# Image tower on one core: reordered engine queues, other PSUM banks, the second norm on GpSimd, and patch steps split while the pipeline fills

## The edit

The lists of TensorE, VectorE and ScalarE are put in another order. The two halves of `mix_values` for an image now stand together at the start of the slot after its scores, where before the first half was in the slot of the scores. The steps are given other PSUM banks (MIX is gone, CW is new), and the waits that guard each bank follow. The products of `weigh` go from three to two. From the first full slot on, GpSimd writes `xhat2`, which VectorE wrote. In the filling lists, slots up to the tenth do three of the five patch steps of the next image after `scores`, and the remaining two at the start of the next slot.

```diff
+HEAD = 3
...
-        M0, E0, MIX, CX, CY, CZ = 0, 2, 4, 5, 6, 7
+        M0, E0, CX, CY, CZ, CW = 0, 2, 4, 5, 6, 7
...
+                if b.i + ADDED >= MAXED:
+                    normalise2(b)
+
+            def normalise2(b):
+                pool.wait_ge(rstd2_done, b.i + 1)
+                pool.wait_ge(turned2, b.i)
+                for t in range(2):
+                    last = nc.gpsimd.tensor_scalar(xhat2[:, t, :], h1[b.ring][:, t, :], mv2[:, t, 0:1], rstd2[:, t:t + 1],
+                                                   ALU.subtract, ALU.mult)
+                last.then_inc(norm2_done, 1)
...
-            def patches(b):
+            def patches(b, first=0, end=STEPS):
+                if first == 0:
+                    wait_patches(b)
+                for s in range(first, end):
+                    last = nc.tensor.matmul(ps[:, CY, 0:N * N], w_tok[0:KROWS, s, :], cols[b.ring % 2][:, :, s, :],
+                                            start=(s == 0), stop=(s == STEPS - 1))
+                if end == STEPS:
+                    last.then_inc(patches_done, 1)
+
+            def wait_patches(b):
                 pe.wait_ge(gathered[b.ring % 2], GATHER_DMAS * b.use(2))
                 if b.has(1):
-                    pe.wait_ge(h0_ready, b.i)
-                last_qk = b.back(PROJECTED + 1 - PATCHED)
-                if last_qk.exists():
+                    pe.wait_ge(h0t_ready, b.i)
+                last_out, last_qk = b.back(ENDING + 1 - PATCHED), b.back(PROJECTED + 1 - PATCHED)
+                if last_out.exists():
+                    pe.wait_ge(h2_ready, last_out.i + 1)
+                elif last_qk.exists():
                     pe.wait_ge(lo_ready, last_qk.i + 1)
-                for s in range(STEPS):
-                    last = nc.tensor.matmul(ps[:, CX, 0:N * N], w_tok[0:KROWS, s, :], cols[b.ring % 2][:, :, s, :],
-                                            start=(s == 0), stop=(s == STEPS - 1))
-                last.then_inc(patches_done, 1)
...
+                ended, added = b.back(ENDING - TURNED), b.back(ADDED + 1 - TURNED)
+                if ended.exists():
+                    pe.wait_ge(mixed_t_ready, ended.i + 1)
+                elif added.exists():
+                    pe.wait_ge(x2t_ready, added.i + 1)
+                nc.tensor.matmul(ps[0:T, CW, 0:SP], zt[:, 0:T], x1t[:, :], start=True, stop=True)
...
-                nc.tensor.matmul(ps[:, CY, 0:T], xhat[:, 0, :], att[:, 0:T], start=True, stop=True)
-                nc.tensor.matmul(ps[:, CY, T:SP], xhat[:, 0, :], att[:, T:SP], start=True, stop=False)
-                nc.tensor.matmul(ps[:, CY, T:SP], xhat[:, 1, :], att[:, SP:SP + T],
+                nc.tensor.matmul(ps[:, CZ, 0:SP], xhat[:, 0, :], att[:, 0:SP], start=True, stop=False)
+                nc.tensor.matmul(ps[:, CZ, T:SP], xhat[:, 1, :], att[:, SP:SP + T],
                                  start=False, stop=True).then_inc(u_done, 1)
...
             def mix_values(b, g):
                 if g == 0:
-                    routed = b.back(ROUTED - MIXING)
-                    if routed.ring % BATCH == 0 and routed.exists():
-                        pe.wait_ge(log_ready, batch_of(routed))
                     pe.wait_ge(v_ready, b.i + 1)
-                    if b.has(1):
-                        pe.wait_ge(mix_ready, b.i)
+                    last_added = b.back(ADDED + 1 - ENDING)
+                    if last_added.exists():
+                        pe.wait_ge(x2t_ready, last_added.i + 1)
+                    elif b.has(1):
+                        pe.wait_ge(mixed_t_ready, b.i)
                 pe.wait_ge(exp_done, 8 * b.i + 4 * g + 4)
                 for kt in range(2):
                     for j in range(4):
                         c = 4 * g + 2 * kt + j % 2
-                        last = nc.tensor.matmul(ps[32 * j:32 * j + 32, MIX, g * SP:(g + 1) * SP],
...
             def project_out(b):
                 pe.wait_ge(mixed_t_ready, b.i + 1)
                 pe.wait_ge(wo_copied, b.i + 1)
-                added = b.back(ADDED - ENDING)
-                if added.exists():
-                    pe.wait_ge(x2t_ready, added.i + 1)
-                for t in range(2):
-                    last = nc.tensor.matmul(ps[0:T, CZ, t * D:(t + 1) * D], mixed_t[:, t * T:(t + 1) * T],
+                projected = b.back(PROJECTED - ENDING)
+                if projected.exists():
+                    pe.wait_ge(lo_ready, projected.i + 1)
+                elif b.has(1):
+                    pe.wait_ge(h2_ready, b.i)
+                for t in range(2):
+                    last = nc.tensor.matmul(ps[0:T, CY, t * D:(t + 1) * D], mixed_t[:, t * T:(t + 1) * T],
                                             wo_in[b.ring % 4][:, :], start=True, stop=True)
...
                 plan = [
-                    (max_scores, maxed, 0), (key_scores, mixing, 0),
-                    (turn_top, topped), (turn_normed1, turned), (attend_out, added), (patches, patched),
-                    (project_z, turned), (mix_values, ending, 1),
-                    (max_scores, maxed, 1), (key_scores, mixing, 1),
-                    (turn_patches, patched), (scores, turned), (row_mix, ending), (route_hidden, routing),
-                    (max_scores, maxed, 2), (key_scores, mixing, 2),
-                    (turn_normed2, added), (project_v, topped), (route_logits, routing), (turn_mixed, ending),
-                    (weigh, turned), (mix_values, mixing, 0),
-                    (max_scores, maxed, 3), (key_scores, mixing, 3),
-                    (project_qk, projected), (project_out, ending),
+                    (mix_values, ending, 0), (mix_values, ending, 1), (key_scores, mixing, 0),
+                    (max_scores, maxed, 0), (turn_normed1, turned), (attend_out, added), (row_mix, ending),
+                    (project_z, turned), (patches, patched), (turn_mixed, ending), (max_scores, maxed, 1),
+                    (key_scores, mixing, 1), (turn_top, topped), (scores, turned), (turn_patches, patched),
+                    (max_scores, maxed, 2), (key_scores, mixing, 2), (project_qk, projected),
+                    (route_hidden, routing), (project_v, topped), (max_scores, maxed, 3), (key_scores, mixing, 3),
+                    (turn_normed2, added), (route_logits, routing), (weigh, turned), (project_out, ending),
                 ]
                 filling = [
-                    (patches, patched), (turn_normed1, turned), (attend_out, added), (turn_patches, patched),
-                    (project_z, turned), (route_hidden, routing), (scores, turned), (route_logits, routing),
+                    (patches, patched, HEAD if n.i <= PROJECTED else 0, STEPS), (attend_out, added),
+                    (turn_normed1, turned), (turn_patches, patched), (project_z, turned), (route_hidden, routing),
+                    (scores, turned), (patches, arriving, 0, HEAD), (route_logits, routing),
                     (project_qk, projected), (weigh, turned), (turn_normed2, added),
                 ]
                 for step, b, *which in filling if n.i < MAXED else plan:
...
-                plan = [(choose, choosing), (maximum, maxed, 0), (maximum, maxed, 1), (add_attention, added),
-                        (maximum, maxed, 2), (maximum, maxed, 3), (tokens, patched), (normalise2, added),
-                        (normalise, ending), (route_relu, routing), (mask_scores, turned), (route_bias, routing),
-                        (maximum, maxed, 4), (maximum, maxed, 5), (measure, patched),
-                        (maximum, maxed, 6), (maximum, maxed, 7),
-                        (split_top, maxed), (finish, ending), (low_halves, projected)]
+                plan = [
+                    (maximum, maxed, 0), (maximum, maxed, 1), (choose, choosing), (normalise, ending),
+                    (add_attention, added), (maximum, maxed, 2), (maximum, maxed, 3), (tokens, patched),
+                    (mask_scores, turned), (maximum, maxed, 4), (maximum, maxed, 5), (route_relu, routing),
+                    (measure, patched), (low_halves, projected), (maximum, maxed, 6), (maximum, maxed, 7),
+                    (route_bias, routing), (finish, ending), (split_top, maxed),
+                ]
                 if n.i < MAXED:
-                    plan = [(choose, choosing), (add_attention, added), (tokens, patched), (measure, patched), (route_relu, routing),
-                            (mask_scores, turned), (route_bias, routing), (normalise2, added), (low_halves, projected)]
+                    plan = [(choose, choosing), (add_attention, added), (tokens, patched), (measure, patched),
+                            (mask_scores, turned), (route_relu, routing), (route_bias, routing),
+                            (normalise2, added), (low_halves, projected)]
...
-                plan = [(exponent, mixing, 0), (exponent, mixing, 1), (keep_x1t, turned), (top_row, topped),
```

(101 more changed lines are left out.)

75 lines of the change are left out of this document (35 added, 40 removed).

## The computation

```python
# B=64, C=3, H=196, 14x14 patches of 14x14 pixels, HID=128, SEQ=197
patches = img.reshape(Bn, C, N_P, P, N_P, P)
patches = patches.transpose(0, 2, 4, 1, 3, 5).reshape(Bn, N_P * N_P, IN_DIM)
tokens = jnp.einsum('bsd,hd->bsh', patches, W) + b
out = jnp.concatenate([cls, tokens], axis=1) + pos
...
def step(state, kvq):
    k_t, v_t, q_t = kvq
    mem = jnp.einsum('bd,bde->be', q_t, state)
    new_state = DECAY * state + LR * jnp.einsum('bd,be->bde', k_t, v_t)
    return (new_state, mem)
final_state, mems = lax.scan(step, state0, (kT, vT, qT))
out = outputs @ Wo + bo
...
scores = jnp.einsum('bhqd,bhkd->bhqk', q, k) / jnp.sqrt(jnp.float32(D_K))
attn = jax.nn.softmax(scores, axis=-1)
out = jnp.einsum('bhqk,bhkd->bhqd', attn, v)
return out.transpose(0, 2, 1, 3).reshape(B, S, D_MODEL) @ wo
...
logits = jax.nn.relu(x.mean(axis=1) @ r_w1 + r_b1) @ r_w2 + r_b2
sel = jnp.argmax(jax.nn.softmax(logits, axis=-1), axis=-1)
...
h = _L0_tok_ref(x, ...)
h = h + _L0_attn_ref(_layernorm(h, axis=-1), ...)
h = h + _L0_ffn_ref(_layernorm(h, axis=-1), ...)
```

## Where the time went without the edit

| | |
|---|---|
| time, median of 3 | 851.34 us (851.13 to 852.95) |
| the profiled execution, time / span | 847.72 / 846.0 us |
| TensorE busy (matmul) | 790.8 us, 93% |
| TensorE weight loads | 653.0 us, 77% |
| VectorE busy | 602.5 us, 71% |
| ScalarE busy | 597.9 us, 71% |
| GpSimd busy | 310.6 us, 37% |
| granted TensorE clock, mean | 0.989 |

### Its profile

How to read it: one execution, slowest core, us unless ns; L and a number is a source line. 1 busy time by engine, 2 the same in 40 slices (tenths; PEclk the granted TensorE clock), 3 DMA queues, 4 the chain that set the end, 5 groups by cost and what they waited for, 6 DMA issues and landing times.

```text
span 846.0 us, 25937 instructions
## 1 busy us (share of the span) xinstructions
PE 790.8 (93%) x8624; PEld 653.0 (77%) x8624; DVE 602.5 (71%) x1956; ACT 597.9 (71%) x1364; POOL 310.6 (37%) x840
## 2 busy tenths in 40 slices
PE   3778899999999999999999999999999999998996
PEld 3666688888888888888888888888888878876774
DVE  3246777778777786878677777777777777777771
ACT  3556587777777877777787778777777777665664
POOL 1466442443344334433433343343434333431100
PEclk9899999999999999999999999999999999999998
DMA  5555645554545555455455544554455555323220
GB/s 141 149 147 157 197 144 163 155 151 140 170 144 150 147 168 161 130 155 163 146 147 161 161 142 144 169 154 141 145 162 157 146 151 154 98 67 119 95 90 20
DMA packets 138705, 120.55 MB, mean 142 GB/s; under 512 B 12606, under 2 KB 138446, under 8 KB 138574
## 3 DMA queue, kind: packets, MB, share of 16 engines
q1 hardware_dynamic: 136898, 118.34, 47.7%
q10 hardware_dynamic: 1676, 0.57, 0.4%
HBM read 30.99 MB, written 6.46 MB: 44 GB/s over the span
## 4 chain that ended last, share of the span: by engine, by line
PE 71%; DVE 14%; issue 7%; SPq 2%; POOL 2%; DMA 1%; ACT 1%; ACTq 1%; POOLq 1%; DVEq 0%
PE ps L425 11%; PE ps L592 11%; PE ps L543 9%; PE ps L515 4%; DVE top L814 4%; PE ps L569 4%; PE ps L530 3%; PE ps L574 3%; PE ps L624 3%; PE ps L474 3%; PE ps L516 2%; PE ps L484 2%; PE ps L450 2%; DVE mixed L840 2%; PE ps L557 2%
## 5 line engine op out<-in xcount | busy, mean ns | idle before, releaser
L814 DVE TENSOR_REDUCE top<-ps 99x2 f32<-99x394 f32 x512 | 265.6, 560 | 131.9 <-PE ps L543 131.9
L948 ACT ACTIVATE prob<-ps 99x396 f32<-99x396 f32 x512 | 227.2, 496 | 70.2 <-PE ps L574 69.6
L886 ACT ACTIVATE packed<-img 84x686 f32<-84x686 f32 x128 | 177.6, 1394 | 0.5 <-DMA img<-in_x 0.5
L425 PE MATMUL ps<-cols,w_tok 126*128 126x196 f32 x640 | 122.8, 339 | 3.1 <-DMA cols<-packed 2.8
L363 POOL TENSOR_TENSOR var<-mv,eps 99x2 f32<-99x2 f32 x64 | 12.6, 197 | 300.3 <-DVE mv L732 299.9
L543 PE MATMUL ps<-stack 64*99 64x198 f32 x1024 | 110.5, 294 | 7.4 <-DVE top L814 4.0
L569 PE MATMUL ps<-top_rows,pick_rows 64*99 64x198 f32 x1024 | 114.3, 254 | 1.7 <-ACT prob L948 1.5
L543 PEld LDWEIGHTS ps<-stack 64*99 64x99 f32 x1024 | 64.1, 161 | 65.3 <-issue 33.7
L574 PE MATMUL ps<-stack 64*99 64x198 f32 x1024 | 113.4, 252 | 0.0
L592 PE MATMUL ps<-prob,v_ones 99*32 99x198 f32 (+1 forms) x2048 | 112.6, 337 | 0.4 <-ACT prob L948 0.4
L425 PEld LDWEIGHTS ps<-cols,w_tok 126*128 126x128 f32 x640 | 109.0, 196 | 4.3 <-DMA cols<-packed 3.4
(11 more groups left out here) (149 smaller groups left out, 1564.7 us busy)
## 6 DMA issues: line engine op xcount, KB each, us to landing
stack<-qk SPq DMA_DIRECT2D x256, 198.0 KB, 2.5
img<-in_x SPq DMA_DIRECT2D x192, 150.1 KB
cols<-packed SPq DMA_DIRECT2D x128, 160.8 KB
cols<-packed SPq DMA_DIRECT2D x64, 128.6 KB
out<-h SPq DMA_DIRECT2D x64, 49.5 KB
out<-h SPq DMA_DIRECT2D x64, 49.0 KB
w_rows<-in_L_tok_W SPq DMA_DIRECT2D x1, 294.0 KB, 3.2
sets<-in_L_ffn_wo SPq DMA_DIRECT2D x3, 64.0 KB
```

The lines of the kernel that those rows point to most:

```text
L425: last = nc.tensor.matmul(ps[:, CX, 0:N * N], w_tok[0:KROWS, s, :], cols[b.ring % 2][:, :, s, :], start=(s == 0), stop=(s == STEPS - 1))
L814: nc.vector.tensor_reduce(top[:, c // 4, first:first + 2], columns, AX.X, ALU.max, negate=True).then_inc(m_read, 1)
L886: last = nc.scalar.activation(packed[b.ring % 2][:, first:end, :], img[b.ring % IMGS][:, :].rearrange("p (x w) -> p w x", w=P)[:, first:en ...
L948: nc.scalar.activation(prob[:, c, :], ps[0:T, E0 + c % 2, 0:CHUNK], ACT.Exp, scale=DK ** -0.5).then_inc(exp_done, 1)
```

## Measured

The kernel now needs 0.83% less time.

The changed kernel takes 844.63 us (median, 841.18 to 847.79), against 852.00 us (851.13 to 852.95) for the kernel before on the same chip: a ratio of 0.9917 (95% interval 0.9896 to 0.9938), 0.8% faster. The profiled execution's span is 845.5 us.

The account below looks back on a forecast made before the run. TensorE was taken to bound the kernel, 98% busy in the steady stretch. Per slot 0.10 + 0.23 - 0.10 = 0.23 us, 12 us over 52 slots, plus about 2 us in the filling, took 851.3 to 837.5 us, range 826 to 850.

Parts of the forecast that it names:

- the emptying gains about nothing: Last slots, after the images run out: about no gain, as both halves of the weighted values now follow the last exponent.
- The full slots: 52 slots of 12.0 us until the images run out: each loses 0.23 us, 12 us in all.
- The merged weighing: Weighing products on TensorE in each slot: three of 0.22 us become one of 0.33 and one of 0.22, saving about 0.1 us.
- The idle time of TensorE: Before the transposes of L484, waiting for VectorE after xhat2: most of about 0.23 us idle per slot goes.
- A new wait of 0.1 us behind ScalarE's pack: ScalarE's second pack of 1.40 us, between last exponent and keep_mix, x1t behind it: costs about 0.1 us a slot.
- GpSimd's norm: GpSimd takes over VectorE's 0.60 us of writing xhat2, so most of TensorE's idle time before the L484 transposes goes.
- The filling: First slots, TensorE busy only 22.99 of 30 us: three patch steps moved into the mask wait return about 2 us.
- The way to the other side: ScalarE's chain from exponent 6 to x1t runs late every slot, TensorE waits 0.5 us: about 862 us; chance of slower 0.14.

## Afterwards

### Why the prediction was wrong

The forecast was 837.5 us; the kernel took 844.63 us, against 852.00 us for the kernel before on the same chip. The direction was right and the gain too large: 7.4 us instead of about 14 (the terms as given add up to 837.3 us). Two steps missed, in opposite directions and each by more than the whole gain. That the time still lies inside the stated range of 826 to 850 us is luck: the two misses, 15 us and 24 us in the traces, nearly cancel.

The slots are dated here by `finish`, the step that ends each image, once a slot.

**The step that failed and decides the outcome is "the emptying gains about nothing".** The last twelve slots went from 96.1 to 119.9 us, 23.8 us longer. The forecast gave no reason for its zero beyond the two halves of the weighted values, which now both come after the last exponent; TensorE did not wait before them in these slots. The main cause is another. The new order puts the patch product between row_mix and turn_mixed, as cover for VectorE's normalisation, and the last patch product is in slot 66 of 78. From then on TensorE stands before turn_mixed until VectorE has written `mixed`: 12.8 us in 12 waits, six of them of about 1.15 us and the longest of 2.23 us. And its granted clock fell: over the twelve slots it was 0.88, where it had been 0.99 before. For nearly the same products TensorE was busy for 98.8 us instead of 86.9, and idle for 21.0 us instead of 9.2, so the waits and the clock each account for about half of the loss.

Three changes to the last slots alone show it. With turn_mixed moved behind the next max_scores and key_scores, the kernel took 827.19 us, 17.6 us less than the change as made when the two ratios (0.9711 and 0.9917) are put on 852 us. With the old lists in the last ten slots it took 827.31 us, with the clock at 1.00 and TensorE busy for 87.4 us. With a patch product that nobody reads in the gap, the twelve slots were 3.1 us shorter although 20 us of work were added.

In the changed kernel the granted clock was 0.51 of full speed, the lower of its two levels (1.2 of 2.4 GHz), in the 5 us after the gap of 2.23 us; it had been 1.00 in the 5 us before. The Trainium skill, TensorE: Matmul & The Clock Gate, section "Part 1: The HAM clock gate (the "warmup" mystery)", states that the clock is gated by how busy the engine has been, with these two levels; by that rule, these traces agree. Not every gap was followed by a fall: after a single wait of 1.20 us in the emptying of the kernel before, and after waits of 0.74 us in slot after slot with the old lists, the clock stayed at 1.00.

**The full slots were undervalued.** The prediction summed 0.23 us a slot, or 12 us; the 51 slots between the first `finish` and the 52nd took 595.1 us instead of 621.9, 26.8 us less, or 0.53 us each. Its terms one by one:

- The merged weighing, forecast at 0.1 us: confirmed. With three products again the slot is 0.12 us longer.
- The idle time of TensorE, 0.23 us, of which most was to go: it all went. From 155 to 420 us TensorE is busy for 264.55 of 265 us where it was 259.94.
- A new wait of 0.1 us behind ScalarE's pack, taken off the sum: it did not come. In the timeline of the changed kernel keep_mix starts when the pack ends, and x1t still reaches TensorE in time.
- Missing from the sum: the two halves of the weighted values cost TensorE 0.81 us each in a slot when they stood apart, from their start to the start of what follows, and 1.49 us together in the changed kernel. That is 0.13 us a slot. It was read from the rows and not tried alone. With it the terms come to 0.48 of the 0.53 us; the rest is not accounted for.

The kernel before:

```profile
402.64 0.88 PE L592 MATMUL ps<-prob,v_ones 99*32 99x198 f32 x16
403.45 0.43 PE L543 MATMUL ps<-stack 64*99 64x198 f32 x4
```

The changed kernel:

```profile
407.88 1.55 PE L623 MATMUL ps<-prob,v_ones 99*32 99x198 f32 x32
...
409.37 0.34 PE L600 MATMUL ps<-top_rows,pick_rows 64*99 64x198 f32 x2
```

**GpSimd's norm.** The prediction took it for the means by which the idle time goes, and that held, but more hangs on it than 0.23 us. With VectorE writing xhat2 again, ahead of two maxima in the new order, TensorE waited 0.89 us for the maxima in a slot, the 51 slots took 617.2 us instead of 595.1, and the kernel took 870.99 us. So 22.2 of the 26.8 us are lost when VectorE keeps the norm at this place; the new order, the banks and the merged weighing without GpSimd still leave 4.7 us. What GpSimd's norm would bring in the old order, or VectorE's at another place, was not tried.

**The filling, forecast to return 2 us.** Without the split steps the kernel took 846.39 us, with a ratio of 0.9948 against 0.9917 for the change. The direction fits, but the intervals overlap, and image 0 arrives up to 4 us apart in executions with the same filling. It stays open.

**The way to the other side** that was named, TensorE waiting in every slot for ScalarE, which is late with its pack, played no part: TensorE's only waits from 155 to 686 us add up to 0.4 us. The danger lay in the emptying instead.

### What to carry to other kernels

When an order of work hides a wait behind another step, look at the slots in which that step no longer exists: the emptying of a pipeline may need a list of its own, as here, where two places in the list of two engines were worth 17.6 us. Repeated idle gaps of TensorE can cost more than their length when its clock falls after them; here TensorE was idle for 11.8 us more over the twelve slots and busy for 11.9 us more with nearly the same products. And a step moved to an engine with room is priced by what stood behind it in its old engine's queue: the 0.60 us of the norm were worth 0.43 us a slot here, where TensorE's idle time in the kernel before was only 0.23 us.

### What the runs showed of the hardware

The same scaling of 99x128 elements is much slower on GpSimd for the second norm than for the first, and both are slower than on VectorE. The groups of the changed kernel (busy us, mean ns of one, idle time before):

```profile
L366 POOL TENSOR_SCALAR xhat<-h,mv,rstd 99x128 f32<-99x128 f32 x114 | 90.1, 799 | 5.9
...
L384 POOL TENSOR_SCALAR xhat<-h,rstd,shift 99x128 f32<-99x128 f32 x128 | 57.2, 456 | 11.3 <-POOL shift L380 11.3
```

and the second norm on VectorE in the kernel before:

```profile
L764 DVE TENSOR_SCALAR xhat<-h,mv,rstd 99x128 f32<-99x128 f32 x128 | 38.2, 341 | 0.6 <-POOL rstd L357 0.5
```

The second norm subtracts and multiplies, the first multiplies and adds, with shape and type alike; on GpSimd the former took 799 ns and the latter 456 ns, and on VectorE the former took 341 ns. Why was not tried. It cost TensorE next to nothing here: its two waits for this norm from 155 to 686 us add up to 0.4 us, and GpSimd was busy for 47% of the span. One thing more: after some 530 us in which TensorE waited for 0.4 us in all, the clock stayed at 1.00 in the emptying when the old lists were used there.
